# Low weight parts made in quarters on GpSimd, and the down weights' low parts made twice and stored in the third step

**Profile.** One profiled execution on the slowest core, in us unless ns is written; L12 is line 12 of the kernel. 1 busy time (PEld: TensorE's weight loads), 2 busy tenths in 40 slices (PEclk: granted clock), 3 DMA queues, 4 the chain that ended last, 5 costly groups with the idle time before them and its releaser, 6 DMA issues.

```text
span 1351.1 us, 23501 instructions
## 1 busy us (share of the span) xinstructions
PE 1308.3 (97%) x7707; PEld 1065.9 (79%) x7712; DVE 892.7 (66%) x2550; ACT 578.4 (43%) x1223; POOL 420.6 (31%) x403
## 2 busy tenths in 40 slices
PE   6589889999999999999999999999999999999998
PEld 4389777788788878888878888887878887878898
DVE  5776767777577766777677776778657776653412
ACT  5445434543454425444345434544254443431111
POOL 5658732322223322223123222323222231211111
PEclk9899999999999999999999999999999999999999
DMA  7698969786686949877497867969488784842353
GB/s 289 219 301 262 298 192 235 174 199 161 190 209 156 223 126 231 196 188 206 134 235 180 194 159 195 206 157 219 127 227 208 176 199 142 190 126 94 120 198 136
DMA packets 270744, 259.28 MB, mean 192 GB/s; under 512 B 183072, under 2 KB 213280, under 8 KB 270624
## 3 DMA queue, kind: packets, MB, share of 16 engines
q1 hardware_dynamic: 247744, 236.13, 65.7%
q10 hardware_dynamic: 22880, 21.65, 6.5%
HBM read 149.42 MB, written 20.97 MB: 126 GB/s over the span
## 4 chain that ended last, share of the span: by engine, by line
PE 90%; POOL 4%; DVE 2%; issue 1%; ACT 1%; DMA 1%; ACTq 1%; SPq 0%; DVEq 0%; POOLq 0%
PE down_ps L856 26%; PE gate_ps L878 26%; PE up_ps L878 25%; PE pv_ps L807 5%; PE score_ps L778 4%; PE turn_ps L746 2%; POOL gu_lo L1318 1%; DMA x_pairs<-gu_dram 1%; PE pt_ps L789 1%; ACTq L482 1%; DVE x_in L959 1%; POOL dn_lo L1324 1%; PE up_ps L856 0%; POOL gu_hi L1329 0%; DVE x_pairs L1080 0%
## 5 line engine op out<-in xcount | busy, mean ns | idle before, releaser
L1311 POOL TENSOR_TENSOR h_lo<-h_full,h_hi 128x512 fp32r<-128x512 f32 (+1 forms) x144 | 170.2, 1182 | 513.3 <-ACT h_hi L1226 513.3
L1149 ACT ACTIVATE probs<-probs,neg_max 128x128 f32<-128x128 f32 (+1 forms) x512 | 208.7, 449 | 186.3 <-DVE neg_max L1009 180.9
L1226 ACT ACTIVATE h_hi<-h_full 128x512 fp32r<-128x512 f32 (+1 forms) x144 | 84.2, 585 | 338.2 <-DVE h_full L1069 337.0
L878 PE MATMUL gate_ps<-yt_hi,gu_hi 128*128 128x512 f32 (+1 forms) x576 | 215.7, 374 | 4.7 <-DVE h_full L1061 2.7
L878 PE MATMUL up_ps<-yt_hi,gu_lo 128*128 128x512 f32 (+1 forms) x576 | 218.8, 380 | 0.0
L878 PE MATMUL gate_ps<-yt_hi,gu_lo 128*128 128x512 f32 (+1 forms) x576 | 218.6, 379 | 0.0
L878 PE MATMUL up_ps<-yt_hi,gu_hi 128*128 128x512 f32 (+1 forms) x576 | 213.4, 371 | 0.0
L878 PE MATMUL gate_ps<-yt_lo,gu_hi 128*128 128x512 f32 (+1 forms) x576 | 212.3, 369 | 0.0
L878 PE MATMUL up_ps<-yt_lo,gu_hi 128*128 128x512 f32 (+1 forms) x576 | 212.1, 368 | 0.0
L1009 DVE CUSTOM_DVE_ANT_0 probs<-score_ps,mask 128x128 f32<-128x128 f32 x472 | 149.7, 354 | 81.1 <-PE score_ps L778 79.3
L856 PE MATMUL down_ps<-dn_hi,h_hi 128*128 128x512 f32 x498 | 200.0, 402 | 2.8 <-ACT h_hi L1226 2.1
(11 more groups left out here) (118 smaller groups left out, 2020.3 us busy)
## 6 DMA issues: line engine op xcount, KB each, us to landing
gu_lo<-gu_lo_dram SPq DMA_DIRECT2D x128, 512.0 KB, 4.5
dn_lo<-dn_lo_dram SPq DMA_DIRECT2D x64, 512.0 KB, 4.0
stacks<-split SPq DMA_DIRECT2D x342, 64.0 KB, 2.5
stacks<-split ACTq DMA_DIRECT2D x318, 64.0 KB, 3.1
gu_lo_dram<-gu_lo SPq DMA_DIRECT2D x16, 512.0 KB, 5.7
out_dram<-x_pairs SPq DMA_DIRECT2D x32, 256.0 KB, 4.4
x_in<-x_dram SPq DMA_DIRECT2D x15, 512.0 KB, 4.5
ctx_in<-ctx_dram SPq DMA_DIRECT2D x15, 512.0 KB, 5.3
```

The source lines that it names most:

```text
L878: mm = pe.matmul((gate_ps, up_ps)[u][:, columns(step)], gu_lo[:, gu_lo_buffer(i, a), u, k] if term == 2 else gu_hi[:, a, u, k], (yt_lo if ...
L1149: act.activation(p, p, ACT.Exp, bias=neg_max[:, t % 2, tile:tile + 1], scale=-1.0).then_inc(exp_done, 1)
L1226: act.activation(h_hi[:, j % per, columns(step)], h_full[:, j % 2, columns(step)], ACT.Copy).then_inc(h_hi_done, 1)
L1311: pool.tensor_tensor(h_lo[:, j % per, columns(step)], h_full[:, j % 2, columns(step)], h_hi[:, j % per, columns(step)].bitcast(F32), ALU.s ...
```

**Starting point.**

| | before |
|---|---|
| median of 3 runs | 1352.38 us (1351.71 to 1354.35) |
| the profiled execution, its own time | 1353.1 us |
| its span in the profile | 1351.1 us |
| PE busy over the span | 1308.3 us, 97% |
| GpSimd busy over the span | 420.6 us, 31% |
| PE busy in 0 to 70 us, 70 to 200 us, 200 to 1351 us | 44.9, 117.5, 1145.9 us |
| granted TensorE clock, 40 to 50, 60 to 70 and 70 to 80 us | 0.66, 0.62, 0.87 |
| busy share of the DMA engines, 10 to 20 us and 50 to 60 us | 0.61, 0.10 |

**Task.**

```python
def attention(query, key, value):           # 16 heads of 32, causal over 256 keys
    scores = where(causal, -inf, einsum('bhqd,bhkd->bhqk', q, k) * 32 ** -0.5)
    return einsum('bhqk,bhkd->bhqd', softmax(scores), v)

x = x + attention(layernorm(x), ctx, ctx)
y = layernorm(x)
x = x + einsum('bsh,dh->bsd', silu(einsum('bsd,hd->bsh', y, w_gate)) * einsum('bsd,hd->bsh', y, w_up), w_down)
```

**Modification.**

- GpSimd makes each low part of the weights (128x1024) with four instructions of 128x256 in place of one.
- In the first step it makes only the low part of gate/up 0; those of gate/up 1 and down 0 come after the first step's program.
- The down weights' low parts are made in two buffers, one group further ahead, in the second step and again in the third, and are stored in the third; they are read back from the fourth step on.
- Two of the 24 pieces are rounded before the first step's ticks, the rest about 1.3 ticks earlier than before. Batch 1 is loaded right behind the first five pieces, with semaphores of its own, and the x of batch 0 for the residual after it.
- Twelve matmuls on constants stand ahead of the first step's first transpose of y.
- In the second step the norm and the transpose of the last two tiles stand a third of a tick earlier, the splits of the first two a third to two thirds of a tick later; one split of values (batch b 0, half 1) in each step stands at tick 4 in place of 2.

```diff
...
 WARM_FIRST = 14
+WARM_TURN = 12
 WARM_PARTS = (0, 2)
...
 INPUT_NORM = {(11, 1): 1, (27, 1): 2}
-VALUES_1 = {(2, 1): (0, 1), (12, 1): (1, 0), (18, 1): (1, 1), (28, 1): (2, 0)}
+VALUES_1 = {(4, 1): (0, 1), (12, 1): (1, 0), (18, 1): (1, 1), (28, 1): (2, 0)}
 VALUES_2 = {(t + 1, 2): which for (t, _), which in VALUES_1.items()}
...
             {(36, 2): 0, (37, 0): 1, (37, 1): 2, (37, 2): 3})
-TAIL_SECOND = TAIL._replace(split={(34, 1): 0, (35, 0): 1, (36, 0): 2, (36, 1): 3})
+TAIL_SECOND = TAIL._replace(norm={(30, 1): 0, (32, 1): 1, (34, 2): 2, (35, 0): 3},
+                            turned={(31, 0): 0, (33, 0): 1, (35, 2): 2, (36, 0): 3},
+                            split={(35, 0): 0, (35, 1): 1, (36, 0): 2, (36, 1): 3})
 TAIL_FIRST = Tail({(34, 1): 1}, {(34, 2): 2, (35, 0): 3}, {(35, 0): 2, (35, 1): 3}, {(35, 0): 2, (35, 1): 3})
...
 W_BUFFERS = 5
+LO_PARTS = 4
+EARLY_PIECES = 2
 GU_LO, DN_LO = 3, 2
 PIECES_READ = 33
-BATCH_1_READ = 21
-GU_LO_MADE, DN_LO_MADE, LO_KEPT = (32, 1), (35, 2), 34
+GU_LO_MADE = (32, 1)
...
         x_in_loaded, ctx_loaded, x_att_loaded = sem("x_in_loaded"), sem("ctx_loaded"), sem("x_att_loaded")
+        x_next_loaded, ctx_next_loaded = sem("x_next_loaded"), sem("ctx_next_loaded")
         out_stored = sem("out_stored")
...
+        def loads(n):
+
+            return 16 if n < 2 else 16 * n
+
...
-            return [n for n in range(pieces) if t == FIRST.heads[0] + 2 * n // 3]
+            return [n for n in range(EARLY_PIECES, pieces) if t == FIRST.heads[0] + 2 * (n - EARLY_PIECES) // 3]
...
         def dn_lo_use(i, k):
-            n = groups * (i - 2) + k
+            n = groups * (i - 3) + k
             return n % DN_LO, 16 * (n // DN_LO + 1)
...
         def dn_lo_buffer(i, k):
-            return 0 if i == 1 else dn_lo_use(i, k)[0]
+            return k % DN_LO
...
-                sp.dma_start(x_loaded(1), row(x_batch, 1)).then_inc(x_in_loaded, 16)
-                sp.dma_start(ctx_of(1), row(ctx_batch, 1)).then_inc(ctx_loaded, 16)
+                sp.dma_start(x_loaded(1), row(x_batch, 1)).then_inc(x_next_loaded, 16)
+                sp.dma_start(ctx_of(1), row(ctx_batch, 1)).then_inc(ctx_next_loaded, 16)
...
-            def load_dn(k):
-                sp.dma_start(dn_raw[:], dn_w[k]).then_inc(dn_loaded, 16)
+            def load_dn(n):
+
+                if n < 2 * groups:
+                    sp.wait_ge(dn_lo_done, n)
+                    sp.dma_start(dn_raw[:], dn_w[n % groups]).then_inc(dn_loaded, 16)
...
             def keep_dn_lo(k):
-                sp.wait_ge(dn_lo_done, k + 1)
-                sp.dma_start(dn_lo_dram[k], dn_lo[:, 0].bitcast(F32)).then_inc(dn_lo_stored, 16)
+                sp.wait_ge(dn_lo_done, groups + k + 1)
+                sp.dma_start(dn_lo_dram[k], dn_lo[:, k % DN_LO].bitcast(F32)).then_inc(dn_lo_stored, 16)
...
             def load_dn_lo(n):
-                if n >= groups * pairs:
+                if n >= groups * (pairs - 1):
                     return
-                i, k = 2 + n // groups, n % groups
+                i, k = 3 + n // groups, n % groups
                 if n == 0:
...
                     sp.sem_inc(sp_passed, 1)
-                    sp.wait_ge(down_done, groups * len(SECOND.fed))
-                elif n >= DN_LO:
-
-                    before = (i, k - DN_LO) if k >= DN_LO else (i - 1, k - DN_LO + groups)
-                    step = MIDDLE if before[0] <= pairs else LAST
-                    sp.wait_ge(down_done, sums(*before, step.fed[-1], step) + 1)
+
+                before = (i, k - DN_LO) if k >= DN_LO else (i - 1, k - DN_LO + groups)
+                step = MIDDLE if before[0] <= pairs else LAST
+                sp.wait_ge(down_done, sums(*before, step.fed[-1], step) + 1)
                 b, _ = dn_lo_use(i, k)
...
                             load_gu_lo(h_tiles * (i - 2) + a + GU_LO)
-                        if kind == "down" and b == step.fed[-1] and step is SECOND:
-                            if a + 1 < groups:
-                                keep_dn_lo(a + 1)
-                            if a + 2 < groups:
-                                load_dn(a + 2)
-                            if a + 1 == groups:
+                        if kind == "up" and (i, a) == (1, 1):
+                            load_dn(2)
+                        if kind == "down" and b == step.fed[-1] and i <= 2:
+                            n = groups * (i - 1) + a
+                            if groups <= n + 2 < 2 * groups:
+                                keep_dn_lo(n + 2 - groups)
+                            load_dn(n + 3)
+                            if n + 1 == 2 * groups:
                                 load_dn_lo(0)
                                 load_dn_lo(1)
-                        if kind == "down" and b == step.fed[-1] and step is not SECOND:
-                            load_dn_lo(groups * (i - 2) + a + DN_LO)
+                        if kind == "down" and b == step.fed[-1] and i > 2:
+                            load_dn_lo(groups * (i - 3) + a + DN_LO)
...
                 load_piece(n)
-                if n == 1:
-                    load_x(0, FIRST)
+            load_batch_1()
+            load_x(0, FIRST)
             for t in ticks_of(FIRST):
                 attention(0, t, FIRST)
-                for n in pieces_at(t - 1):
+                for n in range(EARLY_PIECES) if t == FIRST.heads[0] else pieces_at(t - 1):
                     if n + W_BUFFERS < pieces:
                         load_piece(n + W_BUFFERS)
-                if t == BATCH_1_READ:
-                    load_batch_1()
                 if t == PIECES_READ:
...
                     attention(1, t - H_PAIR, SECOND)
-                if t == LO_KEPT:
-                    for n in range(2):
-                        keep_gu_lo(n)
-                        load_gu(n + 2)
-            keep_dn_lo(0)
+            for n in range(2):
+                keep_gu_lo(n)
+                load_gu(n + 2)
             load_dn(1)
...
                     pe.wait_ge(in_normed, 2 * batch(i, g // 4) + 2)
-                    pe.wait_ge(ctx_loaded, 16 * batch(i, g // 4) + 16)
+                    n = batch(i, g // 4)
+                    pe.wait_ge(ctx_next_loaded if n == 1 else ctx_loaded, loads(n))
                 if fills(i, g):
...
+                if step is FIRST and tile == step.y_tiles[0]:
+                    for n in range(WARM_TURN):
+                        keep_busy()
                 pe.wait_ge(y_normed, tokens(i, tile) + 1)
...
-                        if i == 1:
-                            pe.wait_ge(dn_lo_done, a + 1)
+                        if i <= 2:
+                            pe.wait_ge(dn_lo_done, groups * (i - 1) + a + 1)
                         else:
...
-                dve.wait_ge(x_in_loaded, 16 * batch(i, b) + 16)
+                n = batch(i, b)
+                dve.wait_ge(x_next_loaded if n == 1 else x_in_loaded, loads(n))
                 dve.bn_stats(in_stats[:, tile, :], x_loaded(batch(i, b))[:, tile, :]).then_inc(in_stats_done, 1)
...
                 n = batch(i, b)
-                act.wait_ge(ctx_loaded, 16 * n + 16)
+                act.wait_ge(ctx_next_loaded if n == 1 else ctx_loaded, loads(n))
                 if not none(n):
...
             values_first(0, 1, 0)
+            for n in range(EARLY_PIECES):
+                if owner_of(n) == 0:
+                    weights_hi(n)
             split_qk_hi(0, FIRST.heads[0] // 4)
...
                     pool.wait_ge(loaded, count)
-                pool.tensor_tensor(flat(gu_lo[:, j % 2]), raw, flat(gu_hi[:, j].bitcast(F32)), ALU.subtract
-                                   ).then_inc(gu_lo_done, 1)
-
-            def weights_dn_lo(k):
-                if k:
-                    pool.wait_ge(dn_loaded, 16 * k)
-                pool.tensor_tensor(dn_lo[:, 0], dn_raw[:], dn_hi[:, per * k:per * (k + 1)].bitcast(F32), ALU.subtract
-                                   ).then_inc(dn_lo_done, 1)
+                for n in range(LO_PARTS):
+                    cols = slice(n * 2 * kd * P // LO_PARTS, (n + 1) * 2 * kd * P // LO_PARTS)
+                    op = pool.tensor_tensor(flat(gu_lo[:, j % 2])[:, cols], raw[:, cols],
+                                            flat(gu_hi[:, j].bitcast(F32))[:, cols], ALU.subtract)
+                op.then_inc(gu_lo_done, 1)
+
+            def weights_dn_lo(n):
+
+                if n:
+                    pool.wait_ge(dn_loaded, 16 * n)
+                k = n % groups
+                for part in range(LO_PARTS):
+                    h, cols = part * per // LO_PARTS, slice(part % (LO_PARTS // per) * dim * per // LO_PARTS,
+                                                            (part % (LO_PARTS // per) + 1) * dim * per // LO_PARTS)
+                    op = pool.tensor_tensor(dn_lo[:, k % DN_LO, h, cols], dn_raw[:, h, cols],
+                                            dn_hi[:, per * k + h, cols].bitcast(F32), ALU.subtract)
```

(20 more changed lines are left out.)

**After the run.** Change in run time: +0.24%.

The changed kernel takes 1354.46 us (median of 18 runs, 1352.35 to 1358.37), the kernel before 1351.86 us beside it (18 runs, 1347.84 to 1354.85). The ratio is 1.0024, with a 95% interval of 1.0013 to 1.0035: slower by 0.24%, where 0.25% faster was forecast (1349.0 us against the 1352.4 us known then). The profiled execution took 1356.36 us, its span is 1354.6 us.

The account below looks back on a forecast made before the run. TensorE was taken to bound the kernel from about 200 us, with small GpSimd and VectorE chains holding it before; about -9 us removed and +5.5 us added gave net -3.5 us, 1349.0 us, range 1341.5 to 1355.0 (8 in 10).

Parts of the forecast that it names:

- The third step's new work on GpSimd costs nothing: From about 200 us on, TensorE is busy and GpSimd mostly idle, so GpSimd's added third-step work should cost nothing.
- The down low part 1, in front of the low part of h, waits for a late load, 1 to 2 us, once: Second step: its load is issued only after low part 0, adding 1 to 2 us once.
- the prediction's way to a slower kernel: GpSimd bounds the second step, groups pay 0.8 us and more behind late down loads, first step gains 2 us: 1356 us.
- Quarters spare 1.7 us at each of two norms of x_in and cost up to 0.8 us in each of seven groups, about even: Second step: 1.7 us less at each of two places; longer low parts before every other gate add say 4 us.
- A gate/up low part moved behind the first step brings y_in 2 us forward: First step: one of two gate/up low parts ahead of y_in comes later, bringing y_in about 2 us forward.
- The y norm loses the down low part that ran beside it, about 1 us: First step: the down low part that ran beside the y norm is gone, sparing about 1 us.
- Earlier rounding, constant matmuls and the earlier tail, 2 to 3 us together: Earlier rounding and loading, the constant matmuls and the earlier tail may together spare 2 to 3 us.

**Why the prediction was wrong.**

The main cause of the slowdown is where the down weights' low parts 1 and 2, and the loads for them, stand in the order of GpSimd and SyncE in the second step. They are made one group further ahead, but still from one raw buffer, so each can be loaded only after the one before is made; the first two were late, by 2.0 and 6.8 us of GpSimd's time. The load for low part 2 was moreover issued behind a store that itself waits for GpSimd. It went out at 89.3 us and landed at 95.0; GpSimd, in order, stood 6.8 us at a low part that was needed only a group later, with the low part of h and the gate/up low part 4, both urgent, behind it, and TensorE waited 6.2 us, after 2.7 us for a low part of h some 16 us earlier. With the down part alone put back the kernel took 1345.4 us against 1354.5, and the 9 us lie in one stretch: from the first low part of h of the second step to the down low part that is made once the first group is summed, 11.9 us in place of 21.0. With only the load for low part 2 issued 6 us earlier it took 1349.9 us, which is half of it. With the down part kept whole and all seven low parts placed behind the gate/up low part of the odd tile, their loads a group ahead, it took 1346.8 us.

Point by point:

- *The third step's new work on GpSimd costs nothing: right for the 9 us, not shown to the last microsecond.* From the first low part of h in the third step to that in the fourth it is 158.3 us changed, 158.0 with the down part undone, 157.3 before, one profile each. But the three other kernels with quarters and the same third step took 158.2, 159.2 and 159.9 us, and the quarters alone 157.3, so a cost of 1 to 2 us may be hidden there.
- *The down low part 1, in front of the low part of h, waits for a late load, 1 to 2 us, once: the mechanism was right, and this is the term that failed.* The wait for low part 1 was 2.0 us. The same wait for low part 2, 6.8 us, was not in the sum, though late down loads were named in the prediction's way to a slower kernel. The sum also left out what these low parts hold up behind them: TensorE's 2.7 us at the low part of h and 6.2 us at the gate/up low part. The term of 1 to 2 us, once, measured 9.
- *Quarters spare 1.7 us at each of two norms of x_in and cost up to 0.8 us in each of seven groups, about even: wrong by 5 us in their favour.* The pair of VectorE instructions took 3.43 us before and 1.54 and 1.81 after, 1.6 to 1.9 less, as forecast. The cost was overcounted: with the quarters alone two ordinary groups grew by 0.9 and 0.7 us, one shrank by 0.4 and one stayed. And the gain was undercounted: each of the two groups with such a norm shrank by 2.4 us net, though TensorE's wait for x_in fell only from 2.9 to 1.3 us. The rest fits the clock: behind the 2.9 us it was granted 0.50 from 100 to 103 us, the lower level of 1.2 GHz, and 0.83 over 100 to 110 us, where with the quarters it was 1.00; by an estimate from these rows, 3 us at half the clock cost 1.5 us. The first step gained 2.2 us as well, at its y norm. Alone the quarters give 0.38% (ratio 0.9962, 0.9948 to 0.9976). The changed kernel with whole subtractions took 1362.7 us, 8.3 more than with quarters.
- *A gate/up low part moved behind the first step brings y_in 2 us forward: wrong.* The 1/sqrt for it started at 63.06 us, before at 62.83: in the kernel before GpSimd had stood idle for 2.2 us in front of it, for VectorE's variance. TensorE's wait for y_in still fell from 5.1 to 1.3 us, because the constant matmuls filled it. They bring y_in no earlier, but with them the granted clock from 60 to 70 us was 1.00, with the quarters alone 0.66 and before 0.62; the four transposes of y took 0.66 us in place of 1.11, and from that 1/sqrt to the first low part of h it was 11.1 us, with the quarters alone 12.8, before 14.5.
- *The y norm loses the down low part that ran beside it, about 1 us: the gain came, but not in this way.* The norm took 0.53 us in place of 2.10, 1.6 less. It did not lose its neighbour: the gate/up low part that was moved runs there now (63.73 to 66.94 us, the norm starts at 65.12). With the same order and whole subtractions it took 2.10 us again, and with the quarters alone 0.53, so it is the quarters that let it in. They alone gain most of the first step's 3.1 us: the first low part of h started at 75.07 us with them, 74.15 in the changed kernel, 77.28 before.
- *Earlier rounding, constant matmuls and the earlier tail, 2 to 3 us together: not shown.* All of the change but its down part took 1345.4 us, the quarters alone 1346.8; the intervals of the two ratios overlap. The traces, one each, have the 1.7 us gained behind the 1/sqrt of y, and 1.7 us lost at the end of the second step, where the tail was moved: 21.1 us from its last down low part to the third step's first low part of h, 19.4 with the quarters alone. The 1/sqrt of y itself came no earlier.

Without the late down loads the prediction's sum was -5 us (9 gained, 4 lost to the longer making of low parts), and the kernel with the down part undone measured 6.5 us less than before. That it came so near is partly luck: the quarters, taken as about even, gave 5 us, and most of what was hoped of the moved low parts, the constant matmuls and the earlier work did not come.

The way to 1356 us that the prediction named as the strongest against it came close to the measured 1354.5, and its late down loads are what happened. Its main step, every group paying 0.8 us for slower low parts on GpSimd, is not: over the five groups from the second summed group to the seventh the changed kernel took 70.7 us, the kernel with the quarters alone 70.7, the kernel before 71.9.

The Trainium skill, in "SBUF — State Buffer", section "SBUF: two separate sides", says that VectorE and GpSimd share a port pair by an exclusive lock held for the whole instruction, so that a VectorE instruction in a 2-port perf mode, or one with two inputs in SBUF against a GpSimd instruction that reads SBUF, blocks until GpSimd's ends if that started first. No trace tells in which mode VectorE's norm ran, but the times agree: the second norm instruction took 2.56 us when it met a subtraction of 2.5 us, and 0.94 or less when that came in four; and the four took 3.17 us in place of 2.8 where they let it in.

**What to carry to other kernels.**

On an engine that works in order, work done ahead of need belongs behind the urgent work of the group, and its input load must be issued early enough to have landed when the engine gets there; a second output buffer does not let the work move ahead of the refill of its only input buffer. When an instruction moves ahead in one queue, walk through the other queues too: what must the queue that issues its load pass first? A long GpSimd subtraction beside VectorE norms on the critical chain was worth cutting into parts here even though the parts add 0.4 us.

**What the runs showed of the hardware.**

- Cutting one 128x1024 subtraction into four of 128x256 on GpSimd cost 0.4 us (2.8 in place of 2.4) and gave the kernel 5 us; VectorE's 128x512 `tensor_scalar` that meets it took 0.94 in place of 2.56 us.
- A wait of TensorE can cost more than its length: behind the idle 2.9 us at 96 us in the kernel before, the granted clock was 0.50 from 100 to 103 us and 0.83 over 100 to 110 us; around the 6.2 us in the changed kernel it was 0.50 from 99 to 105 us and 0.71 over 100 to 110 us. Behind the 1.3 us that were left with the quarters alone it stayed at 1.00.
- With a wait filled by constant matmuls and the subtractions in quarters, the clock of that stretch was 1.00, with the quarters alone 0.66; with the constant matmuls and whole subtractions it was 0.74. The first step's end got 1.7 us shorter by one trace each; in the time of the kernel this gain could not be separated.
